# Expert preludes in a pipeline, loops of prototypes and experts written out: a hybrid transformer on one Trainium2 core

## What was changed

In the prelude, fronts get two buffers each for xn and xnT (unused quarters of W4K are the second ones) and use PSUM banks 0 and 7 in turn; two fronts are issued ahead, and each wait points two chunks back. The fifth front is gone, its counts are made up by plain increments. The logits of all chunks lie side by side in bank 1 and are read there by the softmax. `spread` is written in four pieces, and TensorE transposes each as it comes. The low halves of the weights are cut into eight pieces, one in each round, between the count and the reading of its result. All `Fori` loops of `experts` and of `proto_layer` are Python loops now, so that their bodies stand in the program once per pass, with constants in place of registers. The rest is unchanged.

```diff
         xacc = xn
-        logit = big_words(24, NT, E)
+        moe_xn = xn[:, :, :], W4K[:, 6, :].rearrange("p (t d) -> p t d", d=D)
+        moe_xnT = xnT[:, :], W4K[:, 5, :]
+        logit = ps[1][:, 0:NT * E].rearrange("p (t e) -> p t e", e=E)
...
# TensorE, proto_layer; the same on ACT and DVE, there without steps.enter and steps.leave
-                with pe.Fori(0, NC - 1) as c:
+                for c in range(NC - 1):
                     chunk(c, True)
                 chunk(NC - 1, False)
...
# TensorE, experts
-                front(s, 0)
-                with pe.Fori(0, NC) as c:
+                def moe_front(c):
+                    pe.wait_ge(xn_ready, NFR * s + c + 1)
+                    if c >= 2:
+                        pe.wait_ge(xT_ready, NFR * s + c - 1)
+                    for t in range(TPC):
+                        mm = pe.transpose(ps[7 * (c % 2)][:, t * P:(t + 1) * P], moe_xn[c % 2][:, t, :], ident[:, :])
+                    mm.then_inc(xT_psum, 1)
+
+                moe_front(0)
+                moe_front(1)
+                for c in range(NC):
                     transposed(s, c)
-                    pe.wait_ge(logit_ready, c + (NC * n + 1))
                     for t in range(TPC):
-                        mm = pe.matmul(ps[1][:, t * E:(t + 1) * E], xnT[:, t * P:(t + 1) * P], m_wg[:, :], start=True, stop=True)
+                        mm = pe.matmul(logit[:, c * TPC + t, :], moe_xnT[c % 2][:, t * P:(t + 1) * P], m_wg[:, :], start=True, stop=True)
                     mm.then_inc(logit_psum, 1)
-                    front(s, c + 1)
+                    if c + 2 < NC:
+                        moe_front(c + 2)
+                pe.sem_inc(xT_psum, 1)
 
                 rounds = (ROUNDS + 1) * n
-                pe.wait_ge(prob_ready, n + 1)
                 for t in range(NT):
+                    if t % TPC == 0:
+                        pe.wait_ge(prob_ready, NC * n + t // TPC + 1)
                     mm = pe.transpose(ps[2 + t // TPC][:, (t % TPC) * P:(t % TPC + 1) * P],
...
# ACT, experts
-                front(s, 0)
-                with act.Fori(0, NC) as c:
-                    act.wait_ge(xT_ready, c + (NFR * s + 1))
-                    act.activation(x16[:, 0, bass.ds(c * CT, CT)], xnT[:, :], ACT.Copy, scale=S_MLP).then_inc(xhi_ready, 1)
-
-                    act.wait_ge(xall_ready, c + (NC * n + 2))
-                    front(s, c + 1)
+                for c in range(NC):
+                    act.wait_ge(xT_psum, NFR * s + c + 1)
+                    if c >= 2:
+                        act.wait_ge(xall_ready, NC * n + c)
+                        act.wait_ge(logit_psum, NC * n + c - 1)
+                    act.activation(moe_xnT[c % 2], ps[7 * (c % 2)], ACT.Copy).then_inc(xT_ready, 1)
+                    act.wait_ge(xT_ready, NFR * s + c + 1)
+                    act.activation(x16[:, 0, c * CT:(c + 1) * CT], moe_xnT[c % 2], ACT.Copy, scale=S_MLP).then_inc(xhi_ready, 1)
+                act.sem_inc(xT_ready, 1)
...
-                with act.Fori(0, NC) as c:
+                for c in range(NC):
                     for e in range(E):
...
# DVE, experts
+                def moe_front(c):
+                    dve.wait_ge(xT_psum, NFR * s + max(c - 1, 0))
+                    for t in range(TPC):
+                        ins = dve.tensor_scalar(moe_xn[c % 2][:, t, :], X[:, c * TPC + t, :], mean[:, c * TPC + t:c * TPC + t + 1],
+                                                rstd[:, c * TPC + t:c * TPC + t + 1], ALU.subtract, ALU.mult)
+                    ins.then_inc(xn_ready, 1)
+
+                def moe_low(c):
+                    dve.wait_ge(xhi_ready, NC * n + c + 1)
+                    here = slice(c * CT, (c + 1) * CT)
+                    dve.scalar_tensor_tensor(x16[:, 1, here], moe_xnT[c % 2], S_MLP, x16[:, 0, here],
                                              ALU.mult, ALU.subtract).then_inc(xall_ready, 1)
-                    dve.wait_ge(logit_psum, c + (NC * n + 1))
-                    dve.tensor_scalar(logit[:, bass.ds(c * TPC, TPC), :], ps[1][:, 0:TPC * E].rearrange("p (t e) -> p t e", e=E),
-                                      1.0, None, ALU.mult).then_inc(logit_ready, 1)
...
+                moe_front(0)
+                moe_front(1)
+                for c in range(NC):
+                    if c + 2 < NC:
+                        moe_front(c + 2)
+                    moe_low(c)
+                dve.sem_inc(xn_ready, 1)
+                dve.wait_ge(logit_psum, NC * (n + 1))
...
-                dve.tensor_tensor(spread, rb.unsqueeze(2).broadcast_to([P, NT, CANDS, E]), col(col(r16[:, :], CANDS), E),
-                                  ALU.mult).then_inc(prob_ready, 1)
+                for c in range(NC):
+                    here = slice(c * TPC, (c + 1) * TPC)
+                    dve.tensor_tensor(spread[:, here, :, :], rb[:, here, :].unsqueeze(2).broadcast_to([P, TPC, CANDS, E]),
+                                      col(col(r16[:, here], CANDS), E), ALU.mult).then_inc(prob_ready, 1)
...
                         steps.mark(dve.tensor_tensor(cand[:, 1:2], thr[:, :], steps_at[:, r + 1:r + 2], ALU.bitwise_or))
+                    if r < ROUNDS // 2:
+                        es = slice(2 * r, 2 * r + 2)
+                        dve.wait_ge(w16_high, 2 * n + 1)
+                        dve.scalar_tensor_tensor(w1_16[:, 1, es, :], m_w1[:, es, :], S_MLP, w1_16[:, 0, es, :],
+                                                 ALU.mult, ALU.subtract).then_inc(w16_ready, 1)
+                    else:
...
                     dve.wait_ge(count_psum, rounds + r + 1)
...
-                dve.wait_ge(w16_high, 2 * n + 1)
-                dve.scalar_tensor_tensor(w1_16[:, 1, :, :], m_w1, S_MLP, w1_16[:, 0, :, :],
-                                         ALU.mult, ALU.subtract).then_inc(w16_ready, 1)
...
                 low_part(0, 0)
-                with dve.Fori(0, NC - 1) as c:
-                    steps.enter(c, 3)
+                for c in range(NC - 1):
                     chunk(c, True)
-                steps.leave(NC - 1)
                 chunk(NC - 1, False)
```

More of the change, by code:

```diff
@@ L1032, in experts @@
                 pe.matmul(ps[6][:, 0:NT * E], ones[:, :], ra.rearrange(flat), start=False, stop=True).then_inc(rank_psum, 1)
-                pe.wait_ge(w16_ready, 2 * (n + 1))
+                pe.wait_ge(w16_ready, ROUNDS * (n + 1))
                 pe.wait_ge(xall_ready, NC * (n + 1) + 1)
@@ L1290, in proto_layer @@
                 front(s, 1)
-                with act.Fori(0, NC - 1) as c:
+                for c in range(NC - 1):
                     chunk(c, True)
@@ L1731, in proto_layer @@
                 scaled(0)
-                with dve.Fori(0, NC - 1) as c:
-                    steps.enter(c, 19)
+                for c in range(NC - 1):
                     chunk(c, True)
-                steps.leave(NC - 1)
                 chunk(NC - 1, False)
@@ L1805, in _ @@
             proto_layer(3, 1)
-            for credit, n in ((amask_ready, 1), (logit_ready, 1), (ye_taken, 2), (hlo_ready, 2), (xall_ready, 1), (r_taken, 2)):
+            for credit, n in ((amask_ready, 1), (ye_taken, 2), (hlo_ready, 2), (xall_ready, 1), (r_taken, 2)):
                 dve.sem_inc(credit, n)
@@ L1925, in experts @@
                         steps.mark(dve.tensor_tensor(cand[:, 1:2], thr[:, :], steps_at[:, r + 1:r + 2], ALU.bitwise_or))
+                    if r < ROUNDS // 2:
[4 more added lines that the diff above has]
+                    else:
+                        bs = slice(4 * r - 2 * ROUNDS, 4 * r - 2 * ROUNDS + 4)
+                        dve.wait_ge(w16_high, 2 * n + 2)
+                        dve.scalar_tensor_tensor(w2_16[:, 1, bs, :], m_w2.rearrange("p e b o -> p (e b) o")[:, bs, :], S_MLP,
+                                                 w2_16[:, 0, bs, :], ALU.mult, ALU.subtract).then_inc(w16_ready, 1)
                     dve.wait_ge(count_psum, rounds + r + 1)
```

14 lines of the change are left out of this document (1 added, 13 removed).

## What the kernel has to compute

```python
w = softmax(-sqrt(max(d2, 0)) / t); topw, topi = top_k(w, 2)
out += topw * (A[topi] @ (B[topi] @ x) + bias[topi])
```

## Where the time went without the edit

| | |
|---|---|
| median of 3 runs | 2102.18 us (2101.61 to 2104.9) |
| the profiled execution | 2108.18 us |
| its span, first to last instruction | 2106.1 us |
| mean granted TensorE clock | 0.923 of full speed |
| PE busy | 1745.9 us (83%) |
| DVE busy | 1301.5 us (62%) |
| ACT busy | 1373.1 us (65%) |
| POOL busy | 67.6 us (3%) |

### Its profile

One profiled execution on the slowest core, in us unless ns is written; L12 is line 12 of the kernel. 1 busy time (PEld: TensorE's weight loads), 2 busy tenths in 40 slices (PEclk: granted clock), 3 DMA queues, 4 the chain that ended last, 5 costly groups with the idle time before them and its releaser, 6 DMA issues. The chain is left out here.

```text
span 2106.1 us, 32620 instructions
## 1 busy us (share of the span) xinstructions
PE 1745.9 (83%) x12806; PEld 737.7 (35%) x12806; DVE 1301.5 (62%) x2300; ACT 1373.1 (65%) x1841; POOL 67.6 (3%) x146
## 2 busy tenths in 40 slices
PE   5858588888888877793796769999999999997388
PEld 4536421111111156563465412222222222223256
DVE  5586700000000086676887789999999898972687
ACT  1113599999999933322574717777777777776266
POOL 2000000000000000110002400000000000000000
PEclk9879889999999988895898979999999999998599
DMA  1000000000000000001000000000000000000000
GB/s 53 1 15 1 0 1 1 1 1 1 1 1 1 1 5 1 1 2 40 1 0 6 1 0 1 1 1 1 1 1 1 1 1 1 1 1 24 17 1 21
DMA packets 10527, 11.14 MB, mean 5 GB/s; under 512 B 1984, under 2 KB 8480, under 8 KB 10400
## 3 DMA queue, kind: packets, MB, share of 16 engines
q1 hardware_dynamic: 10400, 9.36, 1.5%
HBM read 8.25 MB, written 1.05 MB: 4 GB/s over the span
## 5 line engine op out<-in xcount | busy, mean ns | idle before, releaser
L1434 ACT ACTIVATE probs<-banks 128x512 f32<-128x512 f32 x1024 | 529.3, 603 | 187.0 <-PE banks L1166 185.6
L2094 DVE TENSOR_REDUCE W4K<-banks 128x2 f32<-128x1024 f32 x472 | 556.2, 1221 | 65.0 <-PE banks L1176 65.0
L1309 ACT ACTIVATE BIG<-banks 128x1536 f32<-128x1536 f32 x342 | 459.4, 1585 | 2.8 <-PE banks L707 2.6
L1166 PE MATMUL banks<-BIG 128*128 128x512 f16 x1024 | 308.8, 385 | 4.0 <-DVE W4K L2116 2.8
L719 PE MATMUL banks<-BIG 128*32 128x512 f32 x2048 | 275.9, 611 | 6.0 <-DVE W4K L1753 5.6
L1188 PE MATMUL banks<-probs,W4K 128*32 128x512 f32 x2048 | 273.6, 606 | 0.8 <-ACT probs L1434 0.6
L707 PE MATMUL banks<-BIG 32*128 32x512 f16 x1024 | 134.9, 389 | 61.1 <-ACT BIG L1309 60.9
L1166 PEld LDWEIGHTS banks<-BIG 128*128 128x128 f16 x1024 | 81.4, 97 | 290.6 <-ACT probs L1434 249.0
L1753 DVE COPY W4K<-banks 128x512 f32<-128x512 f32 x16 | 11.1, 692 | 268.0 <-PE banks L719 268.0
L1176 PE MATMUL banks<-BIG 64*128 64x512 f16 x944 | 146.7, 385 | 0.6
L1387 ACT ACTIVATE W4K<-banks 128x1024 f32<-128x1024 f32 x64 | 65.4, 1022 | 100.0 <-PE banks L1042 93.1
(11 more groups left out here) (349 smaller groups left out, 1994.5 us busy)
## 6 DMA issues: line engine op xcount, KB each, us to landing
BIG<-in_m_w SPq DMA_DIRECT2D x2, 1024.0 KB, 5.6
BIG<-W4K SPq DMA_DIRECT2D x64, 1.0 KB
out<-X SPq DMA_DIRECT2D x1, 1024.0 KB, 5.1
a_proj<-in_a_proj SPq DMA_DIRECT2D x16, 1.0 KB
BIG<-in_f_B SPq DMA_DIRECT2D x1, 256.0 KB, 2.8
BIG<-in_f_A SPq DMA_DIRECT2D x1, 256.0 KB, 3.1
a_proj<-in_r_wr SPq DMA_DIRECT2D x1, 256.0 KB, 2.7
W4K<-in_r_br SPq DMA_DIRECT2D x1, 256.0 KB, 3.3
```

The source lines that it names most:

```text
L1166: pe.matmul(ps[score_bank(m)], RK[:, head, kt * P:(kt + 1) * P], RQ[:, head, i % NC * CT:(i % NC + 1) * CT], start=True, stop=True).then_i ...
L1309: act.activation(cprobs[:, m % CRING:m % CRING + w, :], banks[:, m % (2 * CW):m % (2 * CW) + w, :], ACT.Exp, scale=1.0 / (S_COS * S_COS * ...
L1434: act.activation(probs[:, kt % 2, j, :], ps[score_bank(m)], ACT.Exp, scale=1.0 / (S_ROT * S_ROT * (DH + RD) ** 0.5)).then_inc(rexp_done, 1)
L2094: dve.tensor_reduce(mxp[:, b % 2, col0:col0 + TPC * NC + 1:TPC * NC], banks[:, bank:bank + 2, :], AX, ALU.max).then_inc(ring_taken, 1)
```

## Measured

Faster: a run takes 1.5% less time than it did.

| | before | after |
|---|---|---|
| median | 2102.72 us (2101.61 to 2104.9, 4 runs) | 2071.02 us (2070.23 to 2072.58, 4 runs) |
| the profiled execution's span | 2106.1 us | 2069.1 us |
| mean granted TensorE clock | 0.923 | 0.932 |

The ratio is 0.9849, 95% interval 0.9832 to 0.9866: 31.7 us less, and by the interval 28.2 to 35.3. The forecast was 26.6 us and 2075.6 us.

What follows compares the result with a forecast made beforehand. Expert preludes were held serial, expert and prototype loops bound by TensorE. Savings of 21.6 (preludes), 4.7 (expert loops) and 0.3 us (prototype loops) sum to 26.6, giving 2075.6 us; 8 in 10 within 2066 to 2083.

Steps and rivals of the forecast that it cites:

- Part 1: Expert preludes: pipelined chunks take 2.68 us each instead of 3.58, saving 4.5 us per prelude.
- Part 2: Expert preludes: the Exp table load runs under TensorE's last logits, saving 1.28 us per prelude.
- Part 3: Expert preludes: probabilities written in four pieces let their transposes start earlier, saving 1.6 us per prelude.
- Part 4: Expert preludes: low halves of the weights move into the eight rounds, hidden by DVE's wait, saving 3.4 us per prelude.
- the charge of 0.05 us a round: Preludes' eight rounds: allowance for the conversion piece's start and extra semaphore, 0.4 us per prelude.
- Part 5: Expert main loops written out: no Gelu reload or DVE jump at chunk boundaries, saving 4.7 us, bounds 2.2 and 5.9.
- Part 6: Prototype loops written out: register work on DVE and ACT goes, saving 0.3 us for both layers, bounds 0 and 2.3.
- Rival A: Prelude chunks: TensorE's clock rises on the way, saving 30.4 us in all, giving 2071.8 us; chance 0.33.
- it rises about as late as there: Prelude chunks: the clock rises some 5.7 us after the start, as in the projection; the other 1.9 chunks take 1.35 us each.
- B: Prelude rounds: the wait cannot hide the conversions, each round grows by about 0.6 us, giving 2084.4 us; chance 0.07.
- C: Prelude chunks: some wait keeps them serial, so pipelining gives nothing, 2084.6 us; chance 0.05.
- Rival D: Written-out loops: instruction fetch starves an engine, 9 more transfers at 4 us each, slower at 2111.6 us; chance 0.03.

Runs made afterwards that it cites:

- exp_load_late: Changed kernel with a one-column ACT copy, waiting for the softmax's difference, put ahead of the Exp; median 2075.24 us, ratio 0.9864 to the kernel before.
- the second profile: The kernel before, unchanged, run and profiled again; median 2103.74 us, ratio 1.0002 to before, profiled span 2101.0 us.
- warm_prelude: Changed kernel plus identity transposes on TensorE in the expert preludes, 44 ahead of the first front and 20 behind the last logits; median 2067.7 us.
- serial_order: Changed kernel with the transposes of chunk c+1 again behind the logits of chunk c, buffers and banks kept; median 2080.37 us, ratio 0.9898 to before.
- dve_loop_back: Changed kernel with only DVE's part of the experts' main loop a register loop again; median 2074.39 us, ratio 0.9859 to before.

## Afterwards

### Why the prediction came out, point by point

The time fell into the range, 4.6 us below the forecast and 1 us below the narrower 2072 to 2079 that the forecast was given for its own mechanisms. The stages' 29.5 us alone would have made 2072.7, inside it. The mechanisms of parts 1 to 5 are there; the terms of parts 1, 4, 5 and 6 were mis-sized.

- **Part 1** was forecast at 9.0 us, measured 10.3. The weight loads set TensorE's pace, as said, but 0.90 + 1.78 = 2.68 a chunk was too dear: in the changed kernel the next loads begin 0.89 us after those of the transposes and 1.56 after those of the logits, whose rows of 1.8 overlap with what follows, 2.45 together. From the first transpose to the maximum it took 10.32 us (947.62 to 957.94), where the prediction had 10.92 and before had 15.50; that is the miss of 0.6 us per layer.
- **Part 2**, 2.6 forecast, is 2.5 measured, and exp_load_late brings back the load of 1.28 us.
- **Part 3**, 3.2 forecast, is 3.4 measured. The first layer gave the 1.6 us of the forecast. The second gave 1.8, because the clock rose under the last of the transposes (0.54 from 1936 to 1938 us, 1.00 from 1938 to 1940), which the sum did not have.
- **Part 4** was forecast at 6.7, measured 7.4. The term that missed is the charge of 0.05 us a round: DVE's piece ends when the count arrives, and the rounds are not longer. That a piece takes 0.69 us and not 0.57 did no harm, as it starts while the row ahead of it still runs (966.69, behind a row of 0.15 from 966.63).
- **Part 5** was forecast at 4.7 with 5.9 as the bound for no stall left; measured were 5.9 with stalls left. The step that failed is the size of the stalls: it was taken from the list of waits, 5.9 in all. By the starts of the matmuls the six boundaries cost 6.8 us before (3.07 - 1.30 = 1.77 at the first), about 0.16 each more than the list has, as the row ahead of a wait is given 1.46 us where the next starts 1.30 behind it when nothing is missing. 1.5 of them are left, so 5.4 of the 5.9 lie at the boundaries: 1.28, 1.25 and 0.73 in the first layer, where the forecast had 1.2, 1.2 and 0.7, and 2.1 in the second, where it had 1.6. The other 0.5 lie ahead of each main part's first output, where the forecast had nothing. The stall that remains is under 0.5 us by the starts, as forecast, and only in the first layer; there DVE's statistics (0.87 us at a chunk's end) stand ahead of the L2006 for which TensorE waits, and the second layer has none.
- **Part 6** was forecast at 0.3, measured 0.0; its lower bound was right. TensorE covers DVE's and ACT's register work.
- The sum was 26.6, the stages show 29.5. Taking the forecast from the median instead of the long first execution was right: the second profile's span was 2101.0.
- **Rival A** did not happen: the clock is 0.50 in the chunks although TensorE works without a break. Its step "it rises about as late as there" fails: behind 5.5 us of the projection's matmuls it rose, behind 10 us of transposes and logits it had not, and in warm_prelude it fell from 1.00 during them. That the measured time is nearer to A's 2071.8 than to the forecast is no evidence for A.
- **Rivals B and C**: no round grew, and no wait ties the chunks; serial_order shows what C would have cost, 3.9 us per layer.
- **Rival D**: 14 transfers of instructions more on all engines, where 9 were estimated for TensorE, and no stall inside the chunks; DVE's loop alone costs the main parts 2.8 us (dve_loop_back). The rule of the Trainium skill (Runtime: NRT & Kernel Launch, "Instruction fetch mechanics"), that straight code is fetched ahead and a jump can stall, had spoken against this rival, and these rows agree with it; that the jump's price is a fetch, no run here shows.

### What to carry to other kernels

Where one buffer makes engines follow one another, the order on the busiest engine is the gain: issue the next front ahead of the work that waits for a copy. Read a stall from the starts of like instructions on either side, not only from the list of waits, and look for a table load and a jump at every loop end. Where the granted clock stands at its lower level in a stretch that sets the end, try added work on TensorE that holds it up, and read the clock of each stretch afterwards: a busy TensorE alone did not do it here.

### What was not expected of the hardware

- With TensorE busy without a break from 947.62 us on, the clock was 0.50 for the whole prelude, and in warm_prelude it fell from 1.00 to 0.50 under the same work, in both layers. With three matmuls of 256 columns in half precision per chunk, 0.49 us together, it stayed at 1.00 in all four preludes of the two kernels that have them. These kernels also run more transposes ahead of the first front (47 and 68 in place of 44); the matmuls were not added alone.
- Nearly unbroken transposes in the rounds (8.97 of 10 us) did not bring a clock of 0.50 back up in the first layer, but the same transposes did in the second, and 20 in a row did in warm_prelude. What decides between them stays open.
- One dip of the clock in the first prototype layer (0.58 from 148 to 152 us) came with an execution that was 3.3 us longer there, in a kernel whose edit lies elsewhere. What brought it about stays open.
